# A decoder layer with a mixture of experts: two experts filled and one brought back by one-hot products

## The chip, the cores and the metric

The kernel runs on one core of a Trainium2 chip. The metric is device time in microseconds (us) of one execution. The core has a matmul engine (TensorE, PE in the rows), a vector engine (VectorE, DVE), a scalar engine (ScalarE, ACT), a general engine (GpSimd, POOL) and a synchronising engine (SyncE, SP) that here issues transfers. Each works through its own queue of instructions in order and waits on semaphores for the others.

## The reference

The input `x` has 8 batches of 128 tokens of 128 numbers. A layer norm and causal attention with 16 heads, then a layer norm and cross attention to a context of 77 tokens, are added to it. The last part is a mixture of 8 experts, on which this change works:

```
router_probs = softmax(x_flat @ gate_w.T)
top_k_probs, top_k_idx = top_k(router_probs, 2)      # then scaled to sum 1
for k in range(2):
    eid, ew = top_k_idx[:, k], top_k_probs[:, k]
    pos = (how many earlier tokens chose eid in round k)
    valid = pos < capacity                           # 160 per round
    disp[eid, pos] += x_flat where valid
    gate = silu(einsum('ecd,efd->ecf', disp, wi_gate)); up = einsum('ecd,efd->ecf', disp, wi_up)
    expert_out = einsum('ecf,edf->ecd', gate * up, wo)
    out += ew * expert_out[eid, pos] where valid
```

## The kernel before

**Stages.** The attention part runs in 32 steps `n` (a batch and four heads each). Around them, one **chain** of small steps for each batch b goes on: attention output `za`, `z` (two halves of a product with `ww_sb`), `stat2` (forms `x1` and its statistics), `rstd2`, a transpose `tr2`, scores `sc2` against the context, `min2`, `p2`, `trp2`, `o2`, `stat3` (forms `x2`), `rstd3`, `tr3`, router logits `lg`, `choice` (the two best experts), `ratio`, `xn3` (normalised rows), `pf` (a product that counts earlier tokens), `weights`, `slots` (a row number for each of the two choices) and `scatter`. The table `PLACE` sets at which quarter of a step each stands: a step of batch b stands at quarter `4 * (4 * b + 6) + PLACE[k]`. Within a quarter each engine does what falls to it, in order of b. So a table of numbers written by hand sets the order of all queues.

**Routing.** `scatter` sends the rows of a batch (128 numbers, a weight and a destination) with two indirect transfers from POOL to `disp` in device memory, to row `slot`. `xn3` of a batch waits in `chain_step` (L790) for the scatters of all batches before it. After the last one, SP loads the rows of each expert, 324 of them in 3 tiles of 108, into `dsp` (L347).

**Experts.** There are 8 experts of 4 quarters; step i of the loops at L617, L887 and L1151 is quarter i. In each, TensorE does gate and up products on rows split in a high and a low part (`split_mm`, three products of 324 columns each), ScalarE does Silu (`sg`) and the high part of `hT` (`hT_hi`), VectorE does `hT` and its low part (`hT_lo`). `down` follows 3 steps later into `oT`; `by_row` turns it back by rows, `weigh` multiplies with the weight into `eo` (two buffers, so expert e waits until the scatters of expert e - 2 have landed, L610), and POOL scatters `eo` to `pairs` with three indirect transfers (L481). The table `AT` sets where these stand: `weigh` of expert e in step 4 e + 7.

**Weights.** They too are split in two parts, `split_hi` on VectorE and `split_lo` on POOL, 24 pieces (three an expert). 18 stand in the attention steps, three between attention and experts, and three in the steps 1 to 3 of the experts.

**End.** When all scatters have landed, `y_sb` is loaded from `pairs` by four transfers of SP and ScalarE, VectorE adds both rows of each token to `x2`, and the result is stored. Products without a use stand at the start (8) and between attention and experts (23, L1149).

## Time and profile before

| | us |
|---|---|
| median of 3 runs | 239.16 |
| lowest and highest | 237.54 and 240.02 |
| time of the profiled execution | 239.65 |
| its span, first to last instruction | 237.8 |
| busy: TensorE | 201.9 |
| busy: ScalarE | 151.7 |
| busy: VectorE | 149.7 |
| busy: POOL | 135.8 |

The profile covers one execution. Busy times add up all instructions of an engine; instructions of TensorE overlap. An engine's share over the whole span says little here, as the stages have different limits.

### The profile page before, as it was taken

What the parts mean: (1) busy time and instruction counts of PE and PEld (TensorE: products, weight loads), DVE (VectorE), ACT (ScalarE), POOL (GpSimd) and SP (SyncE); (2) the same over time, 40 slices, a digit from 0 to 9 for tenths busy, and PEclk for the clock granted to TensorE, in tenths of its full rate; (3) what the DMA queues carried; (4) which work ended last, traced back from release to release, by engine and by line L of the source; (5) the groups of instructions that cost most, each with busy time, mean ns of one, the idle gap of its engine ahead of it and who ended that gap; (6) DMA issues with size and microseconds to landing.
All of it is one profiled execution on the core that took longest, in us unless ns stands there. A gap on an engine that the chain in (4) does not pass through costs nothing.

```text
span 237.8 us, 4717 instructions
## 1 busy us (share of the span) xinstructions
PE 201.9 (85%) x1353; PEld 162.2 (68%) x1353; DVE 149.7 (63%) x635; ACT 151.7 (64%) x508; POOL 135.8 (57%) x190
## 2 busy tenths in 40 slices
PE   5588999999997799999999697839699999999200
PEld 5566777877875677878767475727587999999100
DVE  1445966875996996866879656443198666666005
ACT  2478865979798479799797783220366887877200
POOL 3632344667789679756568877457442544555710
PEclk9999999999999999999999979755999999999855
DMA  6999500302121030400000040000600010100035
GB/s 200 340 304 231 142 1 3 101 33 91 45 88 71 12 122 25 132 24 3 1 22 4 24 132 14 11 22 24 199 30 0 27 26 20 29 28 14 23 92 180
DMA packets 15652, 17.19 MB, mean 72 GB/s; under 512 B 2318, under 2 KB 10673, under 8 KB 15628
## 3 DMA queue, kind: packets, MB, share of 16 engines
q1 hardware_dynamic: 13388, 13.81, 19.0%
q0 software_dynamic: 1664, 2.05, 2.9%
q10 hardware_dynamic: 576, 1.05, 1.3%
q8 instruction: 11, 0.18, 0.3%
q14 instruction: 13, 0.11, 0.1%
HBM read 11.93 MB, written 5.31 MB: 73 GB/s over the span
## 4 chain that ended last, share of the span: by engine, by line
PE 58%; DVE 13%; DMA 7%; issue 7%; POOL 7%; ACT 5%; POOLq 1%; SPq 1%; DVEq 0%; ACTq 0%
PE ps L970 10%; PE ps L925 8%; PE ps L927 7%; PE ps L926 7%; PE ps L1050 6%; PE ps L997 6%; PE ps L981 5%; DMA vw_sb<-v_w 3%; POOL dispatched_rows L456 2%; PE ps L1018 2%; POOL p_sb L465 2%; DVE hT L893 2%; DMA y_sb<-pairs 2%; DVE hT_lo L881 2%; PE ps L1065 1%
## 5 line engine op out<-in xcount | busy, mean ns | idle before, releaser
L465 POOL TENSOR_TENSOR p_sb<-p_sb,sinv 128x512 f32<-128x512 f32 x32 | 34.1, 1065 | 29.3 <-DVE sinv L711 29.2
L540 ACT ACTIVATE p_sb<-s_sb,smin 128x128 f32<-128x128 f32 x128 | 49.9, 397 | 0.5 <-DVE smin L702 0.5
L481 POOL DMA_INDIRECT pairs<-eo,dsp x24 | 23.8, 992 | 23.3 <-ACT eo L612 18.1
L970 PE MATMUL ps<-t_sb,xnT 128*128 128x512 f32 x64 | 34.8, 626 | 1.3 <-ACT t_sb L519 0.8
L702 DVE CUSTOM_DVE_ANT_0 s_sb<-ps,causal 128x128 f32<-128x128 f32 x128 | 29.5, 286 | 6.3 <-PE ps L970 6.1
L925 PE MATMUL ps<-xnT_lo,A_hi 128*128 128x256 f32 x64 | 28.4, 444 | 1.6 <-DVE A_lo L682 1.3
L519 ACT COPY t_sb<-ps 128x512 f32<-128x512 f32 x32 | 18.6, 585 | 16.8 <-PE ps L927 16.2
L540 ACT ACTIVATION_READ_ACCUMULATOR p_sb<-s_sb,smin 128x1 f32 x128 | 24.9, 194 | 0.0
L893 DVE TENSOR_TENSOR hT<-ps,sg 128x324 f32<-128x324 f32 x32 | 15.8, 494 | 14.2 <-ACT sg L623 13.5
L456 POOL DMA_INDIRECT dispatched_rows<-rows,slot x16 | 17.0, 1059 | 8.8 <-issue 6.2
L981 PE MATMUL ps<-ident,p_sb 128*128 128x128 f32 x128 | 19.9, 279 | 2.0 <-POOL p_sb L465 1.9
L997 PE MATMUL ps<-pT_sb,v_sb 128*64 128x128 f32 x256 | 21.5, 290 | 0.0
L630 ACT CAST hT_hi<-hT 128x324 fp32r<-128x324 f32 x32 | 14.9, 465 | 9.3 <-DVE hT L893 8.9
L981 PEld LDWEIGHTS ps<-ident,p_sb 128*128 128x128 f32 x128 | 15.4, 144 | 6.3 <-POOL p_sb L465 3.9
L415 POOL TENSOR_TENSOR w_lo<-w_raw,w_hi 128x512 fp32r<-128x512 f32 x15 | 19.1, 1273 | 0.0
L881 DVE TENSOR_TENSOR hT_lo<-hT,hT_hi 128x324 fp32r<-128x324 f32 x32 | 18.0, 563 | 0.3 <-ACT hT_hi L630 0.3
L927 PE MATMUL ps<-xnT_hi,A_lo 128*128 128x256 f32 x64 | 18.0, 282 | 0.0
L926 PE MATMUL ps<-xnT_hi,A_hi 128*128 128x256 f32 x64 | 18.0, 281 | 0.0
L925 PEld LDWEIGHTS ps<-xnT_lo,A_hi 128*128 128x128 f32 x64 | 12.1, 190 | 8.4 <-issue 7.9
L1050 PE MATMUL ps<-ww_sb,yT_sb 128*128 128x128 f32 x128 | 17.3, 293 | 0.0
L997 PEld LDWEIGHTS ps<-pT_sb,v_sb 128*64 128x64 f32 x256 | 13.6, 138 | 4.8 <-issue 3.3
L1050 PEld LDWEIGHTS ps<-ww_sb,yT_sb 128*128 128x128 f32 x128 | 16.7, 210 | 0.0
(166 smaller groups left out, 532.5 us busy)
## 6 DMA issues: line engine op xcount, KB each, us to landing
w_raw<-wgT SPq DMA_DIRECT2D x8, 256.0 KB, 2.8
w_raw<-wuT SPq DMA_DIRECT2D x8, 256.0 KB, 3.3
w_raw<-wdT SPq DMA_DIRECT2D x8, 256.0 KB, 3.8
dispatched_rows<-blank SPq DMA_DIRECT2D x3, 438.8 KB
dsp<-dispatched_rows SPq DMA_DIRECT2D x8, 164.5 KB
pairs<-blank SPq DMA_DIRECT2D x1, 1024.0 KB, 8.9
x_sb<-x SPq DMA_DIRECT2D x4, 128.0 KB, 4.2
qw_sb<-q_w ACTq DMA_DIRECT2D x2, 256.0 KB, 4.1
```

Of the source, the lines that this page charges most:

```text
L465: g.tensor_tensor(p_sb[:, n % 4, :, :], p_sb[:, n % 4, :, :], sinv[:, n % 4, :].unsqueeze(2).to_broadcast([P, GH, T]), ALU.mult) \
L481: pool.indirect_dma_start(out=pairs, out_offset=bass.IndirectOffsetOnAxis(ap=dsp[0:TILE, e, i, D + 1:D + 2].bitcast(I32), axis=0), in_=eo[ ...
L540: last = a.activation(p_sb[:, n % 4, h, :], s_sb[:, n % 2, h, :], ACT.Exp, bias=smin[:, n % 4, h:h + 1], scale=-1.0, accum_out=ssum[:, n % ...
L702: last = v.tensor_tensor_reduce(out=s_sb[:, n % 2, h, :], in0=ps[:, SC[n % 2], h * T:(h + 1) * T], in1=causal[:, :], scale=1.0, scalar=3e3 ...
L881: v.tensor_tensor(hT_lo[:, e % 2, f, :], hT[:, i % 2, :], hT_hi[:, e % 2, f, :].bitcast(F32), ALU.subtract).then_inc(S["h_lo_ok"], 1)
L925: mm(out_ap, w_hi_ap, m_lo_ap, start=start, stop=False)
L926: mm(out_ap, w_hi_ap, m_hi_ap, start=False, stop=False)
L927: return mm(out_ap, w_lo_ap, m_hi_ap, start=False, stop=stop)
L970: mm(ps[:, SC[n % 2], :], xnT[:, b, :], t_sb[:, t:t + GH // TH, :, b % 2, :].rearrange("p a h t -> p (a h) t"), start=True, stop=True).the ...
L981: last = nc.tensor.transpose(ps[:, PT, j * T:(j + 1) * T], p_sb[:, n % 4, j, :], ident[:, :])
L997: last = mm(ps[r:r + DV, YB, col:col + T], v_sb[:, b % 2, GH * g + j, :], pT_sb[:, n % 2, j, :], start=True, stop=True)
L1050: last = mm(ps[:, m, 0:D], yT_sb[:, b % 2, p, :], ww_sb[:, p, :], start=(p == 0), stop=(p == NP - 1))
```

## The change

**Experts 0 and 1** (`FILLED = 2`). Their rows of batches 0 to 5 go through device memory as before, but are loaded as soon as batch 5 has been scattered. The rows of the last two batches (`BY_HAND`) are brought to their places on TensorE: VectorE compares a row of numbers with each token's slot, which gives a one-hot matrix `oh_slot` for each expert, and a product of the batch's rows with it adds to the transposed rows (`fill`, `fill_batch`). Weights and destinations come by small products (`fill_found`), which `merge_found` puts in place in steps 1 to 3. In the scatter such rows go to a row without use.

**Expert 7** (`LAST`). Its hidden part isn't split; `down_last` gives rows directly, `weigh` follows, and instead of scatters 24 products with a one-hot matrix `to_token` (made by VectorE in steps 16 to 21 from `token`) bring the rows to their tokens, and VectorE adds them from PSUM to `x2`.

**Order.** `PLACE_6` moves batch 6's chain later, `PLACE_7` moves `za` of batch 7 one step (four quarters) earlier. Of the 23 products without a use 3 are left; 8 others stand between steps of the last chain (`KEEP`). The splits 18 to 22 stand in the steps 4, 6, 8, 10 and 12 of the experts; the last, of expert 7's down weights, is gone. Some small tiles of the attention part now lie in the storage of others.

```diff
-        WARM = (8, 23)
+        WARM = (8, 3)
+        KEEP = dict(z=1, tr2=1, sc2=3, trp2=1, o2=1, tr3=1)
         STEPS = range(-1, G + 3 + max(PLACE.values()) // 4)
+        PLACE_6 = dict(PLACE, stat2=5, rstd2=5, tr2=7, x1T=8, sc2=10, min2=10, p2=12, trp2=15, p2T=16, o2=19,
+                       stat3=20, rstd3=21, tr3=21, x2T=21, lg=23, choice=23, ratio=24, xn3=25, pf=25, weights=25,
+                       slots=26, scatter=27)
+        PLACE_7 = dict(PLACE, za=-2)
...
+            sp.wait_ge(S["scattered"], 2 * BY_HAND[0] * 16)
+            for e in range(FILLED):
+                sp.dma_start(held(e)[0:TILE],
+                             disp[e * SLOTS:(e + 1) * SLOTS, :].rearrange("(t p) r -> p t r", t=NT)) \
+                    .then_inc(rows_in[e], 16)
             sp.wait_ge(S["scattered"], 2 * B * 16)
-            for e in range(E):
-                sp.dma_start(dsp[0:TILE, e, :, :],
+            for e in range(FILLED, E):
...
+                            pool.wait_ge(S["wts_ok"], b + 1)
+                            g.tensor_copy(meta[:, b % 2, 0:2], rows[:, b % 2, :, D]).then_inc(S["meta_ok"], 1)
...
-            for i in range(CHUNKS, 3 * E):
+            for i in range(CHUNKS, SPLITS):
                 split_lo(i)
+            pool.wait_ge(S["u_ps"], 1)
+            g.iota(token[:, :, :], pattern=[[1, B], [B, T]], base=0, channel_multiplier=0,
+                   allow_small_or_imprecise_dtypes=True).then_inc(S["token_ok"], 1)
             pool.wait_ge(S["zeroed"], 16)
-            for e in range(E):
+            for e in range(LAST):
...
-                act.wait_ge(S["o_ps"], e + 1)
+                if e < LAST:
+                    act.wait_ge(S["o_ps"], e + 1)
                 if e >= 2:
                     act.wait_ge(added[e % 2], 16 * NT * (e // 2))
+                if e < FILLED:
+                    act.wait_ge(S["found_ok"], 1)
                 for i in range(NT):
-                    a.activation(eo[0:TILE, e % 2, i, :], ps[0:TILE, OUT_B, i * D:(i + 1) * D],
-                                 ACT.Copy, scale=dsp[0:TILE, e, i, D:D + 1]).then_inc(S["eo_ok"], 1)
+                    src = ps[0:TILE, OUT_B, i * D:(i + 1) * D]
+                    if e == LAST:
+                        act.wait_ge(S["last_ps"], i + 1)
+                        src = ps[0:TILE, LAST_B[i], 0:D]
+                    a.activation(eo[0:TILE, e % 2, i, :], src,
+                                 ACT.Copy, scale=held(e)[0:TILE, i, D:D + 1]).then_inc(S["eo_ok"], 1)
...
+                    link(v.tensor_tensor(slotf[:, :], relok[:, :], dump_row[:, b, :], ALU.add))
+                    for e in range(FILLED):
+                        for c, cols in enumerate((slice(0, CAP), slice(CAP, SLOTS))):
+                            last = v.tensor_scalar(oh_slot[:, b % 2, e, cols], iota_s[:, cols], float(e * SLOTS),
+                                                   slotf[:, c:c + 1], ALU.add, ALU.is_equal)
+                        last.then_inc(S["oh_slot_ok"], 1)
+                    link(v.scalar_tensor_tensor(out=relout[:, :], in0=slotf[:, :], scalar=float(FILLED * SLOTS),
+                                                in1=relok[:, :], op0=ALU.is_ge, op1=ALU.mult))
+                    v.tensor_tensor(slot[:, b, :], relout[:, :], dump_row[:, b, :], ALU.add) \
...
+                half = slice(b, b + B // 2)
+                v.tensor_scalar(to_token[0:TILE, i, half, :], token[0:TILE, half, :], dest_f[0:TILE, i:i + 1],
+                                None, ALU.is_equal).then_inc(S["to_token_ok"], 1)
...
+                    dst = hT[:, i % 2, :] if i < LAST * FC else h_last[:, i % FC, :]
+                    if i < LAST * FC:
+                        if i >= 2:
+                            dve.wait_ge(S["h_lo_ok"], i - 1)
+                    v.tensor_tensor(dst, ps[:, UP[i % 2], 0:SLOTS], sg[:, i % 2, :], ALU.mult) \
...
+                if ONE_HOT_AT <= i < ONE_HOT_AT + 2 * NT:
+                    one_hot((i - ONE_HOT_AT) // 2, (i - ONE_HOT_AT) % 2 * (B // 2))
                 if 1 <= i <= 3:
-                    split_hi(3 * (E - 1) + i - 1)
-
+                    merge_found(i - 1)
+                if i >= SPLIT_AT and i < SPLIT_AT + 2 * (SPLITS - CHUNKS) and i % 2 == SPLIT_AT % 2:
+                    split_hi(CHUNKS + (i - SPLIT_AT) // 2)
+            for i in range(B // 2):
+                dve.wait_ge(S["back_ps"], i + 1)
+                two = x2[:, 2 * i:2 * i + 2, :].rearrange("p b d -> p (b d)")
+                v.tensor_tensor(two, two, ps[:, BACK[i], 0:2 * D], ALU.add).then_inc(S["back_ok"], 1)
...
+            def fill(e):
+                pe.wait_ge(rows_in[e], 16)
+                if e == 0:
+                    pe.wait_ge(S["pt_ok"], G)
+                else:
+                    pe.wait_ge(S["slot_ok"], B - 1)
+                for i in range(NT):
+                    mm(ps[:, DT_OF[e], i * TILE:(i + 1) * TILE], held(e)[0:TILE, i, 0:D], ident[0:TILE, 0:TILE],
+                       start=(i == 0), stop=False)
+            def fill_batch(e, b):
+                pe.wait_ge(S["oh_slot_ok"], FILLED * (b - BY_HAND[0]) + e + 1)
+                pe.wait_ge(S["xn3_ok"], b + 1)
+                last = mm(ps[:, DT_OF[e], 0:SLOTS], rows[:, b % 2, 0, 0:D], oh_slot[:, b % 2, e, :],
+                          start=False, stop=(b == B - 1))
+                if b == B - 1:
+                    last.then_inc(S["dT_ps"], 1)
+            def fill_found(e):
+                pe.wait_ge(S["meta_ok"], 2)
+                for i in range(NT):
+                    at = 4 * (e * NT + i)
+                    for b in BY_HAND:
+                        last = mm(ps[0:TILE, FOUND_B, at:at + 4], oh_slot[:, b % 2, e, i * TILE:(i + 1) * TILE],
+                                  meta[:, b % 2, :], start=(b == BY_HAND[0]), stop=(b == B - 1))
+                if e == FILLED - 1:
+                    last.then_inc(S["meta_ps"], 1)
...
+                    if b == B - 1 and k == "pf":
+                        for e in range(FILLED):
+                            fill(e)
                     chain_step(b, k)
+                    if b == B - 1 and k in KEEP:
+                        pe.wait_ge(S["min_ok"], G)
+                        for i in range(KEEP[k]):
+                            mm(ps[:, SC[0], :], split_w(0, 0, 0)[:, 0:P], split_w(0, 0, 0), start=True, stop=True)
...
+            def down_last(f):
+                pe.wait_ge(w_in[LAST % 2], 48 * (LAST // 2 + 1))
+                pe.wait_ge(S["h_ok"], LAST * FC + f + 1)
+                for i in range(NT):
+                    if f == 0 and i == NT - 1:
+                        pe.wait_ge(S["oT_ok"], LAST)
+                    last = mm(ps[0:TILE, LAST_B[i], 0:D], h_last[:, f, i * TILE:(i + 1) * TILE],
+                              w_raw[:, LAST % 2, 2, f * D:(f + 1) * D], start=(f == 0), stop=(f == FC - 1))
+                    if f == FC - 1:
+                        last.then_inc(S["last_ps"], 1)
...
+            for e in range(FILLED):
+                fill_batch(e, BY_HAND[0])
             for i in range(WARM[1]):
-                mm(ps[:, PT, :], split_w(0, 0, 0)[:, 0:P], split_w(0, 0, 0), start=True, stop=True)
-            dispatch(0)
+                mm(ps[:, SC[0], :], split_w(0, 0, 0)[:, 0:P], split_w(0, 0, 0), start=True, stop=True)
+            for e in range(FILLED):
+                fill_batch(e, B - 1)
+            for e in range(FILLED):
...
+            pe.wait_ge(S["h_ok"], E * FC)
+            pe.wait_ge(S["eo_ok"], NT * E)
+            pe.wait_ge(S["to_token_ok"], 2 * NT)
+            for i in range(B // 2):
+                for b in (2 * i, 2 * i + 1):
+                    for j in range(NT):
+                        last = mm(ps[:, BACK[i], b % 2 * D:(b % 2 + 1) * D], to_token[0:TILE, j, b, :],
+                                  eo[0:TILE, LAST % 2, j, :], start=(j == 0), stop=(j == NT - 1))
+                last.then_inc(S["back_ps"], 1)
```

**TensorE, around the last attention step** (L997 before, L1156 after: `attend`). Before, `attend(31)` is followed by batch 6's logits, both halves of batch 7's product with `ww_sb`, batch 6's `pf` and batch 7's `tr2`, `sc2`, `trp2`:

```order
L997 MATMUL ps<-pT_sb,v_sb 64x128 [waits proj_ok,pt_ok]
L997 MATMUL ps<-pT_sb,v_sb 64x128 x3
L1072 MATMUL ps<-gw_centred,x2T 128x8 [waits x2T_ok]
L1050 MATMUL ps<-ww_sb,yT_sb 128x128 [waits gw_ok,slot_ok,vo_ok,y_ok]
L1050 MATMUL ps<-ww_sb,yT_sb 128x128 x3
L1050 MATMUL ps<-ww_sb,yT_sb 128x128 [waits y_ok]
L1050 MATMUL ps<-ww_sb,yT_sb 128x128 x3
L1079 MATMUL ps<-oh,before 128x16 [waits taken_ok,oh_ok]
L1081 MATMUL ps<-taken,ones_b 128x16
L1055 MATMUL ps<-ident,x 128x128 [waits x1_ok]
L1058 MATMUL ps<-qk,bq_bc 128x77 [waits x1T_ok]
L1062 MATMUL ps<-ident,p 77x128 [waits p2_ok]
```

After, in the same place (`vw_sb` and `wkT_sb` now hold what were `vo` and `p2T`; `wq_sb` holds `p`, `woT_sb` holds `x2T`):

```order
L1216 MATMUL ps<-ww_sb,yT_sb 128x128 [waits gw_ok,slot_ok,vo_ok,y_ok]
L1216 MATMUL ps<-ww_sb,yT_sb 128x128 x3
L1156 MATMUL ps<-pT_sb,v_sb 64x128 [waits proj_ok,pt_ok]
L1156 MATMUL ps<-pT_sb,v_sb 64x128 x3
L1228 MATMUL ps<-ident,wq_sb 77x128 [waits p2_ok]
L1216 MATMUL ps<-ww_sb,yT_sb 128x128 [waits y_ok]
L1216 MATMUL ps<-ww_sb,yT_sb 128x128 x3
L1202 MATMUL ps<-w_hi 128x512 [waits min_ok]
L1231 MATMUL ps<-vw_sb,wkT_sb 128x128 [waits p2T_ok]
L1221 MATMUL ps<-ident,x 128x128 [waits x1_ok]
L1202 MATMUL ps<-w_hi 128x512 [waits min_ok]
L1234 MATMUL ps<-ident,x 128x128 [waits x2_ok]
```

The first half of batch 7's product went ahead of `attend(31)`, and batch 6's `trp2`, `o2` and `tr3` now stand behind it, with products of `w_hi` between them.

TensorE goes on after with batch 7's `sc2`, three products without a use, batch 6's `lg` and `pf`, and only then batch 7's `trp2`:

```order
L1224 MATMUL ps<-qk,bq_bc 128x77 [waits x1T_ok]
L1202 MATMUL ps<-w_hi 128x512 [waits min_ok]
L1202 MATMUL ps<-w_hi 128x512 x2
L1238 MATMUL ps<-gw_centred,woT_sb 128x8 [waits x2T_ok]
L1245 MATMUL ps<-oh,before 128x16 [waits taken_ok,oh_ok]
L1247 MATMUL ps<-taken,ones_b 128x16
L1228 MATMUL ps<-ident,wq_sb 77x128 [waits p2_ok]
L1202 MATMUL ps<-w_hi 128x512 [waits min_ok]
L1231 MATMUL ps<-vw_sb,wkT_sb 128x128 [waits p2T_ok]
```

Before, nothing of batch 6 stood between batch 7's `sc2` and `trp2`.

**VectorE, ahead of batch 7's `x2`.** Before, batch 6's `slots` end and batch 7's scores, `s2inv` and `x2` follow:

```order
L818 TENSOR_REDUCE pos<-prod 128x2
L820 TENSOR_TENSOR rel<-pos,sbase 128x2 [waits sbase_ok,dve_step]
L821 SCALAR_TENSOR_TENSOR relok<-pos,rel 128x2 [waits dve_step]
L823 TENSOR_TENSOR slot<-relok,dump_row 128x2 [waits dve_step]
L770 SCALAR_TENSOR_TENSOR s_sb<-ps,rstd,ctxT_sb 128x77 [waits rstd2_ok,p2_ok,s2_ps]
L774 TENSOR_REDUCE s2min<-s_sb 128x1 [waits s2_ok]
L778 RECIPROCAL s2inv<-s2sum 128x1 [waits p2_ok]
L782 SCALAR_TENSOR_TENSOR x<-ps,s2inv,x 128x128 [waits s2inv_ok,o2_ps]
```

After, batch 6's `slots` with the comparisons stand directly ahead of batch 7's `x2`:

```order
L892 TENSOR_TENSOR rel<-pos,sbase 128x2 [waits sbase_ok,dve_step]
L893 SCALAR_TENSOR_TENSOR relok<-pos,rel 128x2 [waits dve_step]
L899 TENSOR_TENSOR slotf<-relok,dump_row 128x2 [waits dve_step]
L902 TENSOR_SCALAR oh_slot<-iota_s,slotf 128x160 [waits dve_step]
L902 TENSOR_SCALAR oh_slot<-iota_s,slotf 128x164
L902 TENSOR_SCALAR oh_slot<-iota_s,slotf 128x160
L902 TENSOR_SCALAR oh_slot<-iota_s,slotf 128x164
L906 SCALAR_TENSOR_TENSOR relout<-slotf,relok 128x2
L908 TENSOR_TENSOR slot<-relout,dump_row 128x2 [waits dve_step]
L854 SCALAR_TENSOR_TENSOR x<-ps,s2inv,x 128x128 [waits s2inv_ok,o2_ps]
```

What moved is all of batch 6's `slots`, from ahead of batch 7's scores to behind them.

**POOL, the scatter of batch 6 and batch 7's `rstd3`.** Before and after, the scatter stands ahead of it; after, batch 6's `weights` end later and have a copy more:

```order
L456 DMA dispatched_rows<-rows,slot 4640x130 [waits wts_ok,slot_ok,pool_step]
L456 DMA dispatched_rows<-rows,slot 4640x130
L423 TENSOR_SCALAR rstd<-mv 128x1 [waits ratio_ok,mv3_ok]
L424 TENSOR_TENSOR rstd<-rstd,minus_half 128x1 [waits pool_step]
L441 TENSOR_SCALAR denom<-ratio 128x1 [waits scattered,ratio_ok]
```

The next rows are those of after, in the same place:

```order
L499 TENSOR_TENSOR rows<-ratio,rows 128x1 [waits pool_step]
L503 COPY meta<-rows 128x2 [waits wts_ok]
L510 IOTA rows 128x2 [waits scattered]
L515 DMA dispatched_rows<-rows,slot 4640x130 [waits wts_ok,slot_ok,pool_step]
L515 DMA dispatched_rows<-rows,slot 4640x130
L479 TENSOR_SCALAR rstd<-mv 128x1 [waits ratio_ok,mv3_ok]
L480 TENSOR_TENSOR rstd<-rstd,minus_half 128x1 [waits pool_step]
```

Its place among POOL's rows is the same, but what it waits for (`slot_ok`) moved back on VectorE.

**POOL, from the last scatter of rows to the first of results.** Before:

```order
L456 DMA dispatched_rows<-rows,slot 4640x130 [waits wts_ok,slot_ok,pool_step]
L456 DMA dispatched_rows<-rows,slot 4640x130
L415 TENSOR_TENSOR w_later<-w_raw,w_later 128x512 [waits w_hi_ok] x6
L481 DMA pairs<-eo,dsp 2048x128 [waits eo_ok,zeroed]
L481 DMA pairs<-eo,dsp 2048x128 [waits eo_ok] x23
```

After:

```order
L515 DMA dispatched_rows<-rows,slot 4640x130 [waits wts_ok,slot_ok,pool_step]
L515 DMA dispatched_rows<-rows,slot 4640x130
L471 TENSOR_TENSOR w_later<-w_raw,w_later 128x512 [waits w_hi_ok] x5
L537 IOTA token 128x1024 [waits u_ps]
L543 DMA pairs<-eo,dsp_filled 2048x128 [waits eo_ok,zeroed]
L543 DMA pairs<-eo,dsp_filled 2048x128 [waits eo_ok] x5
L543 DMA pairs<-eo,dsp 2048x128 [waits eo_ok] x15
```

The five `split_lo` that are left wait for VectorE's steps 4 to 12, and `token` and all scatters of results stand behind them.

## Rows read from the trace of the kernel before

**Rows 1.** The page: span, TensorE and its granted clock in 40 slices.

```profile
span 237.8 us, 4717 instructions
PE   5588999999997799999999697839699999999200
PEclk9999999999999999999999979755999999999855
```

**Rows 2.** The chain that ended last, at the hand-over: start us, us, what.

```profile
164.19 2.31 DMA dispatched_rows<-rows,slot
166.52 2.65 DMA dsp<-dispatched_rows
...
169.75 0.44 ACT dT_hi L597
...
170.76 0.41 PE ps L925
```

**Rows 3.** The same chain, at the end.

```profile
226.25 2.26 DMA pairs<-eo,dsp
228.58 3.73 DMA y_sb<-pairs
```

**Rows 4.** Timeline of ScalarE, steps 12, 15, 16 and 31.

```profile
190.15 0.46 ACT L623 ACTIVATE sg<-ps 128x324 f32<-128x324 f32 x1
...
194.99 0.88 ACT L612 ACTIVATE eo<-ps,dsp 108x128 f32<-108x128 f32 x3
...
196.11 0.46 ACT L623 ACTIVATE sg<-ps 128x324 f32<-128x324 f32 x1
...
218.17 0.43 ACT L623 ACTIVATE sg<-ps 128x324 f32<-128x324 f32 x1
```

**Rows 5.** Timeline of TensorE, end of attention and hand-over.

```profile
148.52 1.12 PE L997 MATMUL ps<-pT_sb,v_sb 128*64 128x128 f32 x8
...
150.02 2.94 PE L1050 MATMUL ps<-ww_sb,yT_sb 128*128 128x128 f32 x16
...
160.65 7.80 PE L1149 MATMUL ps<-w_hi 128*128 128x512 f32 x23
```

**Rows 6.** Timeline of TensorE, an earlier batch, 100 to 121 us.

```profile
110.67 1.95 PE L1050 MATMUL ps<-ww_sb,yT_sb 128*128 128x128 f32 x16
```

**Rows 7.** Timeline of VectorE, batch 7's chain.

```profile
157.72 0.35 DVE L782 SCALAR_TENSOR_TENSOR x<-ps,s2inv,x 128x128 f32<-128x128 f32 x1 [1.54 <-PE ps L1065]
...
159.59 0.17 DVE L798 MAX8 top<-ps 128x8 f32<-128x8 f32 x1 [0.97 <-PE ps L1072]
...
160.44 0.41 DVE L791 TENSOR_SCALAR rows<-x,mv,rstd 128x256 f32<-128x256 f32 x1
...
161.72 0.16 DVE L823 TENSOR_TENSOR slot<-relok,dump_row 128x2 int32<-128x2 f32 x1
```

**Rows 8.** Timeline of POOL, scatters of batches 6 and 7.

```profile
156.99 0.96 POOL L456 DMA_INDIRECT dispatched_rows<-rows,slot  x1 [0.30 <-issue]
158.71 0.23 POOL L423 TENSOR_SCALAR rstd<-mv 128x1 f32<-128x1 f32 x1 [0.76 <-DVE mv L744]
...
162.64 1.24 POOL L456 DMA_INDIRECT dispatched_rows<-rows,slot  x1 [1.01 <-DVE slot L823]
```

**Rows 9.** Timeline of POOL and VectorE, splits in the experts' steps.

```profile
176.76 1.28 POOL L415 TENSOR_TENSOR w_later<-w_raw,w_later 128x512 fp32r<-128x512 f32 x1 [0.77 <-DVE w_later L835]
...
177.01 1.38 DVE L881 TENSOR_TENSOR hT_lo<-hT,hT_hi 128x324 fp32r<-128x324 f32 x1
...
178.32 0.41 DVE L835 CAST w_later<-w_raw 128x512 fp32r<-128x512 f32 x1
...
181.18 0.48 DVE L881 TENSOR_TENSOR hT_lo<-hT,hT_hi 128x324 fp32r<-128x324 f32 x1
```

**Rows 10.** Timeline of POOL, first and third scatter of expert 6.

```profile
219.79 0.99 POOL L481 DMA_INDIRECT pairs<-eo,dsp  x1 [2.08 <-ACT eo L612]
...
222.37 0.99 POOL L481 DMA_INDIRECT pairs<-eo,dsp  x1 [0.30 <-issue]
```

129 lines of the change are left out of this document (103 added, 26 removed).

## The prediction

> **What bounds the kernel now.** I read the page first: a span of 237.8 us in which TensorE is busy in nearly every slice, except for a dip three quarters of the way and the last three slices [rows 1]. Those two holes are what the change works on, so I followed the chain that ended last through them, and then the timelines of the engines around them.
>
> The first hole is the hand-over from routing to the experts. The last batch's chain ends in its second scatter, issued at 164.19 and landed 2.31 us later; the reload takes 2.65, and the experts' first product starts at 170.76 [rows 2]. The second hole is the end: the last scatter of expert 7 (226.25, 2.26), then the load of the pairs (228.58, 3.73), which the adds wait for [rows 3]. Between them (170.76 to about 218) TensorE sets the pace: ScalarE's Silu of step 12 starts at 190.15 and that of step 16 at 196.11, so four steps, one expert, cost 5.96 [rows 4].
>
> I write b6 and b7 for batches 6 and 7, and step i for quarter i of the 32 quarters of experts. The sum is made against the profiled run (span 237.8, time 239.65), 0.49 above the median of 239.16; I take that off at the end by applying the difference to the median. A change of under 1% (2.4 us) is about what a measurement of this kernel can't tell from none.
>
> **Part 1, b7's first half-product goes ahead of the last attention step.** TensorE was waiting there anyway: `attend(31)` starts at 148.52, and the 16 pieces of L1050 fill 150.02 to 152.96 [rows 5]. Eight of them leave the path. In a window at full clock 16 take 1.95, so 0.12 each, and here 2.94, so 0.18 each [rows 5, 6]: 1.0 to 1.5 gained. I take 1.5, the local row.
>
> **Part 2, b6's chain is moved later, into b7's.** Now b6's choice, rows and slots stand in the queues between b7's steps. After b7's `x1` (about 151.3) VectorE does b6's `x2`, then b7's scores; TensorE runs b6's transpose, three products without a use and b6's logits, ending near 154.0, an estimate. Then VectorE does b6's choice, rows and slots; for b7 before they went from 159.59 to 161.88 (161.72 + 0.16), 2.3 [rows 7], and b7's `trp2` may pass on TensorE only after the choice. New are `slotf` (0.2), four one-hot comparisons and two more small operations (0.3). A comparison has 160 columns; the nearest row is L791, 256 columns in 0.41, so 0.23 from start to start: 0.9 for four. That is 154.0 + 2.3 + 1.4: b7's `x2`, which stands behind all this, starts near 157.7. Before it started at 157.72 [rows 7]. **The 1.5 us of part 1 are gone again.**
>
> Worse, b6's scatter now lies late too. Before, its second issue began at 156.99, ahead of b7's `rstd3` at 158.71, and cost b7 nothing [rows 8]. Now slots(6) are ready at 157.7; from slot to issue it was 161.88 to 162.64, 0.76; the second issue comes 1.55 after the first (162.64, 164.19) and lands 2.31 later [rows 2, 8]. So 157.7 + 0.76 + 1.55 + 2.31 = 162.3. b7's normalised rows (L791) wait for `scattered` of all earlier batches and for `rstd3`, which POOL does behind both issues. They started at 160.44 [rows 7] and now start at 162.3: **1.9 lost**.
>
> **Part 3, experts 0 and 1 without the round trip.** From 162.3: rows and slots as from 160.44 to 161.88, 1.4 [rows 7] with `slotf` in the place of the last, 0.2 for its wait and two comparisons 0.5 bring expert 0's one-hot to 164.4. The filling product is fp32 over 324 columns; four passes over columns, by L1050's 128 columns in twice 0.12 [rows 6], give 0.6: 165.0. Then ScalarE's copy 0.44 and VectorE's 0.51 as at 169.75 to 170.76 [rows 2]: the operands of expert 0 stand at 166.1. But TensorE still has the fill of expert 1 (0.6) and the 12 small products of `fill_found`, of two pieces each. The nearest row is again L1050, whose pieces load 128 columns of fp32 weights: 24 x 0.11 = 2.6. First product at 165.0 + 0.6 + 2.6 = 168.3 rather than 170.76: **2.5 gained**. Its bounds: 4.6 if `fill_found` hides behind the copies (start at 166.1), and below nothing if the clock is at its half level (the second rival). The rows of experts 2 to 7 are ready later (slot near 165.2, + 0.76 + 1.55 + 2.31 + 2.65 = 172.5), but expert 2's are wanted only in step 4, near 174.5: hidden by 2 us. The loads of experts 0 and 1 wait only for the scatters up to b5's, which lie ahead of b6's at 156.99 in POOL's queue [rows 8] also before; they are in long before 164.
>
> **Part 4, the splits of the last weights move into the experts, and POOL's queue with them.** Before, three of six stood in the hand-over. Each `split_lo` that meets `hT_lo` stretches it from 0.48 to 1.38 [rows 9]. Now five meet it, in steps 4 to 13, every other step; a pair of steps then costs VectorE some 3.3 (two `hT`, two `hT_lo`, one split at 0.41 a start, 0.9 of stretch, a `dT_lo`) against 2.98 from TensorE, but before three came in a row. Net 0.7 lost.
>
> The larger thing is the order on POOL. The scatter of expert 0 now stands behind `split_lo` number 22, whose VectorE half is in step 12, and behind `token`. From Silu(12): 2.2 until that split is done (Silu, `hT`, `hT_lo`, `dT_lo` and the split, each about as long as the split's 0.41), 1.28 for POOL's half [rows 9], about 1.2 for `token` (1024 elements written; I take the 512 read and written in 1.28 as its size), 0.2 to issue, 2.58 until the third issue starts (219.79 to 222.37) and 2.26 to land [rows 3, 10]: 9.7. ScalarE wants it for `weigh(2)` 4.84 after Silu(12) (190.15 to 194.99) [rows 4], and everything of ScalarE queues behind it. **A stall of 4.8 us** on ScalarE in step 15. TensorE has two steps in hand: without the stall it would begin step 18 about 2.45 after Silu(16), with it 0.9 after, so 1.5 is absorbed: 3.3 lost, bounds 2 to 4.5. The comparisons for the last expert (512 columns, steps 16 to 21) lie on VectorE with 0.3 to hide in; only step 16, with two small operations more, sticks out: 0.8 lost.
>
> **Part 5, the last expert.** Its down product is fp32 against raw weights: 24 pieces of 0.11, 2.7, but `oT`, its copy and the turn back by rows go. The last Silu starts at 218.17 [rows 4], when TensorE has all else behind it; with 2.7 and some 0.7 for the three `eo`, and 0.2 of waits, they are ready near 221.7; 48 pieces of 0.11 bring everything back by 227.0, the four adds by 227.5. What ends the tail is then expert 6's scatter: third issue 222.37 [rows 10], + 2.26 + 0.07, so the load of the pairs starts at 224.7 rather than 228.58: **3.9 gained**. The 5.3 us of products back are hidden under the load (ends 228.4); at half clock they would end near 232 and take the gain away.
>
> **The sum.** -2.5 (hand-over) + 0.7 (splits) + 3.3 (stall) + 0.8 (step 16) - 3.9 (tail) = -1.6. With the z product's range and half of the bound of `fill_found` as a small pull I keep **-1.8**: span 236.0, and 239.16 - 1.8 = **237.4**. Own range 235.2 to 239.2.
>
> **Rival 1, the stall is not there or b6 doesn't hold b7** (faster). If `token` is short and VectorE runs ahead of my count, or if b6's slots end 2 us sooner, 3.5 more come off: 237.4 - 3.5 = 233.9. For it: my count of part 2 is a sum of many short waits, and the rows of before show b7's chain idle on every engine. Against: the order of the queues is fixed, and 9.7 against 4.8 is a wide gap. Chance 0.27.
>
> **Rival 2, the clock** (slower). Before, TensorE stood at 0.50 until the 23 products without a use (from 160.65) [rows 5] had run for some 5 us: the clock row has two slices of 5, from 154.6 to 166.5, and 9 from there [rows 1]. Of them 3 are left, with 8 more spread through the chain. If the clock is at 1.2 GHz when the fills come, fills and `fill_found` take 3.2 more and the first steps 0.8 more: 237.4 + 4.0 = 241.4. It decides between the last fill of b6 and that of b7, where TensorE waits 1 to 2 us. The fp32 fills themselves keep the engine busy, which speaks against. Chance 0.18. The Trainium skill ("TensorE: Matmul & The Clock Gate", What's actually happening) says that the default state is throttled and that activity releases it. That is the direction of rows 1 too.
>
> **Rival 3, `fill_found` costs next to nothing.** Then expert 0 starts when its operands stand, at 166.1, and 2.2 more come off: 235.2. For it: each piece streams only 4 columns. Against: each loads its own 108 columns of fp32 weights. Chance 0.15. The same page of the Trainium skill (Wait — 56ns, not 53.3ns?) has about 25 ns as the least from start to start of small products; by that alone the 24 pieces would be 0.6, which is this rival. No row of this trace has fp32 pieces that short.
>
> **Chances.** Main case 0.40, rival 1 0.27, rival 2 0.18, rival 3 0.15. Faster by over 1% (under 236.8): rivals 1 and 3 and a tenth or so of the main case's low end, less their own misses: 0.45. Slower by over 1% (over 241.5): half of rival 2: 0.10. Within 1%: 0.45. The range takes in rivals 1 and 3 and most of rival 2: 232.8 to 241.6.
>
> **What would show it.** In the trace of after: b7's `x2` near 157.7 (part 2); b7's rows waiting on the scatter (1.9); expert 0's first product near 168.3 with 2.6 of small products ahead of it; `eo` of expert 2 waiting some 4.8 us on a DMA, POOL never idle before it; one load of pairs starting about 4 us nearer to the last Silu. I am wrong if POOL's queue is clear by step 12, if b6's slots don't stand ahead of b7's `x2`, or if the products back outlast the load.

## The result, and the profile after

The changed kernel takes 244.69 us (median of 4 runs, 242.72 to 245.53) against 239.51 for the kernel before (4 runs): ratio 1.022, interval 1.013 to 1.031. In a second set of rounds it took 244.54 against 237.56, ratio 1.027 (1.020 to 1.034). The forecast was 237.4: it had the sign wrong, and the time lies 3.1 above the end of its range (241.6). Every ratio here is of fast runs alone (those less than 1.5% above the fastest of their kernel in a set of rounds), while the medians are of all runs. The profiled run took 245.53, of which the span is 243.4. The page, as in [rows 1]:

```profile
span 243.4 us, 4925 instructions
...
PE 216.4 (89%) x1436; PEld 176.7 (73%) x1436; DVE 157.5 (65%) x662; ACT 149.7 (61%) x503; POOL 134.8 (55%) x197
...
PE   6888999999997799999999688779999984999870
...
PEclk9999999999999999999999887956799996799997
```

The deepest slice of the hole in the middle of TensorE's row, a 3 before, is a 7 now. A new hole stands at the 34th slice (the 4), with a clock of 6 there and 7 in the next slice, where there was 9.

I split the span at marks that both kernels have. Batch 7's `x1` is VectorE's first add of its chain, T0 the first expert product, and "load" the start of the load of pairs.

| stretch | before | after | difference | forecast |
|---|---|---|---|---|
| start to the first softmax reciprocal on VectorE | 18.91 | 19.64 | +0.73 | 0 |
| from there to b7's `x1` | 134.09 | 134.42 | +0.33 | -1.7 |
| `x1` to b7's `x2` | 4.72 | 6.10 | +1.4 | +1.7 |
| `x2` to b7's rows | 2.72 | 4.63 | +1.9 | +1.9 |
| rows to T0 | 10.32 | 7.00 | -3.3 | -4.3 |
| T0 to the last Silu | 47.41 | 54.53 | +7.1 | +4.8 |
| last Silu to the load | 10.41 | 7.74 | -2.7 | -3.9 |
| load to the end | 9.22 | 9.34 | +0.1 | 0 |

The sum is +5.6, the difference of the spans. The +0.73 at the start is no term of the change: two executions of one later kernel (e3_both, e12_both) have 19.09 and 20.91 there. VectorE's timeline answers to [rows 7] (start, duration, engine, line, what; in brackets the wait before and what ended it):

```profile
146.01 0.28 DVE L831 SCALAR_TENSOR_TENSOR x<-ps,x_sb 128x128 f32<-128x128 f32 x1
...
154.06 0.29 DVE L831 SCALAR_TENSOR_TENSOR x<-ps,x_sb 128x128 f32<-128x128 f32 x1 [4.39 <-PE ps L1216]
...
160.16 0.35 DVE L854 SCALAR_TENSOR_TENSOR x<-ps,s2inv,x 128x128 f32<-128x128 f32 x1
...
164.79 0.42 DVE L863 TENSOR_SCALAR rows<-x,mv,rstd 128x256 f32<-128x256 f32 x1 [1.84 <-DMA dispatched_rows<-rows,slot]
...
166.28 0.95 DVE L902 TENSOR_SCALAR oh_slot<-iota_s,slotf 128x160 f32<-128x160 f32 x4
...
169.70 0.50 DVE L960 TENSOR_TENSOR dT_lo<-ps,dT_hi 128x324 fp32r<-128x324 f32 x1 [2.21 <-ACT dT_hi L659]
```

146.01 and 154.06 are the `x1` of batches 6 and 7, 160.16 is b7's `x2`, 164.79 b7's rows. The bracket there is the wait that part 2 names, on b6's scatter. TensorE in the same place, which answers to [rows 5] and [rows 2]:

```profile
161.84 2.88 PE L1098 MATMUL ps<-ident,dsp_filled 108*128 108x108 f32 x12
...
164.61 2.51 PE L1105 MATMUL ps<-oh_slot,rows 128*128 128x324 f32 x4
166.44 1.95 PE L1339 MATMUL ps<-w_hi 128*128 128x512 f32 x3
168.19 1.55 PE L1105 MATMUL ps<-oh_slot,rows 128*128 128x324 f32 x4
169.58 2.35 PE L1116 MATMUL ps<-meta,oh_slot 128*108 128x4 f32 x24
171.79 0.40 PE L1053 MATMUL ps<-dT_lo,w_hi 128*128 128x324 f32 x1
```

The fills' 12 pieces take 2.88, 0.24 each: TensorE stands at half clock. The three products without a use (166.44, 1.95) end at about 168.2, and b7's filling products start behind them, though expert 0's one-hot stood at about 166.75 (two of the four comparisons, from 166.28). `fill_found` starts at 169.58 and ends near 171.8. All but `fill_found`'s are slower than in e1_pool, which had more of the clock (0.82 from 158 to 162, against 0.57) and has 2.29, 2.25, 1.12 and 1.36 for the first four rows.

The stall, as in [rows 4]; Silu(i) is the Silu of step i. ScalarE, then POOL, whose queue is the cause:

```profile
196.92 0.43 ACT L694 ACTIVATE sg<-ps 128x324 f32<-128x324 f32 x1
201.88 0.89 ACT L683 ACTIVATE eo<-ps,dsp 108x128 f32<-108x128 f32 x3 [4.52 <-DMA pairs<-eo,dsp_filled]
...
202.99 0.46 ACT L694 ACTIVATE sg<-ps 128x324 f32<-128x324 f32 x1
```

```profile
195.49 1.04 POOL L537 IOTA token<- 128x1024 f32 x1
196.72 1.09 POOL L543 DMA_INDIRECT pairs<-eo,dsp_filled  x1 [0.20 <-issue]
...
199.45 0.99 POOL L543 DMA_INDIRECT pairs<-eo,dsp_filled  x1 [0.30 <-issue]
```

The scatter of expert 0 is issued from 196.72, behind the last split and `token` (1.04). ScalarE stands in front of expert 2's `eo` until it has landed, 4.52 us. TensorE in the stall, and then the two windows behind it (the third number from the right is the granted clock):

```profile
204.03 0.64 PE L1053 MATMUL ps<-dT_lo,w_hi 128*128 128x324 f32 x1 [4.17 <-DVE hT L1012]
...
205.82 0.47 PE L1053 MATMUL ps<-hT_lo,w_hi 128*128 128x324 f32 x1
206.09 0.47 PE L1054 MATMUL ps<-hT_hi,w_hi 128*128 128x324 f32 x1
```

```profile
204.00:208.00 4.00, 3.96 (x15) 3.97 (x16) 3.93 (x11) 2.27 (x6) 3.08 (x4) 0.50 0.12 31
208.00:212.00 4.00, 4.00 (x25) 3.93 (x25) 2.85 (x8) 2.93 (x9) 1.55 (x3) 0.78 0.07 20
```

TensorE waits 4.17 us and comes back at a granted clock of 0.50, 1.2 GHz: 0.27 from product to product (205.82, 206.09), where 0.15 is usual at full clock (169.06 to 169.21 in e1_pool). The tail, the chain and then TensorE, as in [rows 3]:

```profile
230.89 3.15 DMA pairs<-eo,dsp
234.06 3.85 DMA y_sb<-pairs
237.94 0.43 DVE x L1033
```

```profile
230.33 5.60 PE L1369 MATMUL ps<-eo,to_token 108*128 108x128 f32 x48 [0.65 <-issue]
```

The products back take 5.60 and end at 235.9, under the load. But the last scatter takes 3.15 from issue to landing where it took 2.26 [rows 3].

### The profile page after: what moved, and what is told of

It is laid out like the page before. It is cut to its first block, busy times and chain, and to the rows that moved or that the text cites. A ratio compares the mean times of both kernels' runs of the same rounds, so it can differ in the third digit from the quotient of the medians.

```text
span 243.4 us, 4925 instructions
## 1 busy us (share of the span) xinstructions
PE 216.4 (89%) x1436; PEld 176.7 (73%) x1436; DVE 157.5 (65%) x662; ACT 149.7 (61%) x503; POOL 134.8 (55%) x197
## 4 chain that ended last, share of the span: by engine, by line
PE 63%; DVE 12%; POOL 7%; issue 7%; DMA 5%; ACT 3%; POOLq 1%; DVEq 0%; ACTq 0%
PE ps L1129 10%; PE ps L1053 8%; PE ps L1055 8%; PE ps L1054 7%; PE ps L1156 6%; PE ps L1216 6%; PE ps L1140 4%; PE ps L1177 2%; POOL dispatched_rows L515 2%; POOL p_sb L524 2%; DMA y_sb<-pairs 2%; PE ps L1046 2%; PE ps L1105 2%; DMA x_sb<-x 1%; DVE hT_lo L966 1%
## 5 line engine op out<-in xcount | busy, mean ns | idle before, releaser
L1012 DVE TENSOR_TENSOR hT<-ps,sg 128x324 f32<-128x324 f32 x28 | 13.8, 494 | 15.1 <-ACT sg L694 9.9
L543 POOL DMA_INDIRECT pairs<-eo,dsp x15 | 15.2, 1012 | 12.4 <-ACT eo L683 9.0
L1156 PE MATMUL ps<-pT_sb,v_sb 128*64 128x128 f32 x256 | 21.9, 294 | 0.0
L471 POOL TENSOR_TENSOR w_later<-w_raw,w_later 128x512 fp32r<-128x512 f32 x8 | 10.3, 1285 | 18.4 <-DVE w_later L920 18.4
L701 ACT CAST hT_hi<-hT 128x324 fp32r<-128x324 f32 x28 | 13.0, 466 | 11.9 <-DVE hT L1012 11.8
L1053 PE MATMUL ps<-dT_lo,w_hi 128*128 128x324 f32 x40 | 14.5, 363 | 4.2 <-DVE hT L1012 4.2
L1156 PEld LDWEIGHTS ps<-pT_sb,v_sb 128*64 128x64 f32 x256 | 13.9, 141 | 5.0 <-issue 3.6
```

Of the source, the lines that this page charges most:

```text
L471: g.tensor_tensor(split_w(1, e, k), w_raw[:, e % 2, k, :], split_w(0, e, k).bitcast(F32), ALU.subtract).then_inc(S["w_lo_ok"], 1)
L1053: mm(out_ap, w_hi_ap, m_lo_ap, start=start, stop=False)
L1156: last = mm(ps[r:r + DV, YB, col:col + T], v_sb[:, b % 2, GH * g + j, :], pT_sb[:, n % 2, j, :], start=True, stop=True)
```

## The experiments

"Changed" is the changed kernel. All medians come with their own runs of the kernel before. Executions of one kernel differ by up to 3%, and their granted clock goes with it: in one set the kernel before took 235.75 at a mean clock of 0.956, 239.0 at 0.942 and 242.81 at 0.922.

One kernel moves between sets of rounds, too: e3_both has a ratio of 0.996 (0.992 to 1.000) in one set and, as e12_both, 0.986 (0.981 to 0.991) in another. So a difference of 1% between sets shows nothing, and I compare stretches of the trace, at like clocks where there are such.

The column "clock" is the granted clock from 138 to 142 us, the end of attention. It doesn't tell of a second drop: from 148 to 152 the kernel before has 0.63 and 0.52, the changed one 0.58 and 0.57 (0.54 and 0.61 in e5_again); from 146 to 150 e1_pool has 0.72 and 0.50, e4_order 0.50 and 0.68, e16_zaback 0.50 and 0.67, each in stretches of 2 us. e14_memory has 0.50 from 150 to 152. All others have 1.00 from 146 to 152.

| run | median | of before | clock | reciprocal to `x1`(7) | `x1`(7) to T0 | first to last Silu | last Silu to load |
|---|---|---|---|---|---|---|---|
| before | 239.51 | 1 | 0.57 | 134.09 | 17.76 | 46.67 | 10.41 |
| changed | 244.69 | 1.022 | 0.57 | 134.42 | 17.73 | 53.67 | 7.74 |
| changed again (e5_again) | 244.54 | 1.027 | 0.58 | 134.59 | 17.59 | 53.56 | 7.64 |
| e1_pool | 238.30 | 1.000 | 1.00 | 133.12 | 16.21 | 48.18 | 8.03 |
| e2_place | 241.36 | 1.012 | 0.68 | 133.52 | 16.00 | 52.77 | 7.47 |
| e3_both | 235.51 | 0.996 | 1.00 | 132.09 | 16.11 | 48.17 | 7.64 |
| e12_both (e3_both again) | 237.37 | 0.986 | 0.74 | 133.19 | 16.49 | 48.78 | 8.03 |
| e4_order | 242.34 | 1.021 | 1.00 | 133.12 | 19.61 | 47.33 | 10.41 |
| e7_best | 235.98 | 0.991 | 0.57 | 133.36 | 15.53 | 48.19 | 7.79 |
| e8_noidle | 236.88 | 0.995 | 0.57 | 133.44 | 15.74 | 48.15 | 7.74 |
| e9_noza | 236.40 | 0.988 | 1.00 | 131.36 | 16.52 | 48.77 | 7.82 |
| e14_memory | 238.36 | 0.999 | 0.50 | 136.01 | 17.43 | 48.05 | 8.04 |
| e16_zaback | 241.19 | 1.016 | 1.00 | 132.10 | 16.52 | 52.83 | 7.78 |
| e11_best | 236.06 | 0.981 | 1.00 | 132.05 | 14.97 | 48.11 | 7.46 |
| e13_best | 233.58 | 0.983 | 1.00 | 131.43 | 14.92 | 48.16 | 7.39 |
| e17_confirm | 233.59 | 0.985 | 0.50 | 134.15 | 13.17 | 47.53 | 7.39 |
| e18_nokeep | 233.61 | 0.984 | 1.00 | 131.38 | 15.45 | 48.09 | 7.17 |

**POOL's queue (e1_pool).** The changed kernel, with the scatter of expert 0 ahead of three of the splits and of `token`.

```diff
-            for i in range(CHUNKS, SPLITS):
-                split_lo(i)
-            pool.wait_ge(S["u_ps"], 1)
-            g.iota(token[:, :, :], ...
-            for e in range(LAST):
+            for i in range(CHUNKS, CHUNKS + 2):
+                split_lo(i)
+            scatter_out(0)
+            split_lo(CHUNKS + 2)
+            pool.wait_ge(S["u_ps"], 1)
+            g.iota(token[:, :, :], ...
+            for i in range(CHUNKS + 3, SPLITS):
+                split_lo(i)
+            for e in range(1, LAST):
```

> The changed kernel with only the order of POOL's queue altered: the scatter of expert 0 is issued behind the splits 18 and 19 and ahead of 20 to 22, `token` goes between 20 and 21. Theory A (the stall of 4.52 us at the weighing of expert 2, and the half clock of TensorE behind it, are what makes the change slow): the stall is gone, the last Silu comes 4 to 6.5 us earlier than in the changed kernel (stall 3.3 to 4.5, products at half clock behind it up to 2), time near 239, that is 5 under the changed kernel's 244.7 and equal to the kernel before within 1.5. Rival B (the splits that meet `hT_lo` are the cost, and the stall only fills time that VectorE needs anyway): less than 2 us gained, above 242.7, and TensorE then waits for VectorE's `hT` in the stretch in which it waited for ScalarE.

238.30, level with the kernel before (interval 0.995 to 1.005). The stretch of the Silus is 5.5 shorter, and Silu(12) to Silu(16) takes 6.89 instead of 11.21. Theory A holds. The new order has a price of its own, on VectorE and POOL around step 11:

```profile
185.42 1.73 DVE L973 TENSOR_TENSOR hT_lo<-hT,hT_hi 128x324 fp32r<-128x324 f32 x1
...
188.38 1.41 DVE L973 TENSOR_TENSOR hT_lo<-hT,hT_hi 128x324 fp32r<-128x324 f32 x1
```

```profile
185.47 1.32 POOL L471 TENSOR_TENSOR w_later<-w_raw,w_later 128x512 fp32r<-128x512 f32 x1
186.71 1.06 POOL L549 IOTA token<- 128x1024 f32 x1
188.14 1.29 POOL L471 TENSOR_TENSOR w_later<-w_raw,w_later 128x512 fp32r<-128x512 f32 x1 [0.37 <-DVE w_later L927]
```

Split, `token` and split run on POOL one behind another, and beside them `hT_lo` takes 1.73 and 1.41 and a `split_hi` 0.98, against 0.48 and 0.42 alone: Silu(11) to Silu(12) takes 2.95, twice the usual step.

**Batch 6's chain (e2_place), and both (e3_both).**

```diff
-        PLACE_6 = dict(PLACE, stat2=5, rstd2=5, tr2=7, ...
+        PLACE_6 = PLACE
```

> The changed kernel with batch 6's chain put back at the places of all batches (batch 7's early half-product kept). Theory A (batch 6's scatter and its slots in the queues of batch 7 hold batch 7's rows and its x2): batch 7's rows no longer wait for a DMA (1.84 us there), its x1 comes 1 to 2 us earlier, and the first expert product starts at 168 to 170 rather than 171.8; time 2 to 3.5 under the changed kernel, near 242. Rival B (the attention end is late for the clock, not for the order): x1 and the first expert product move by under 1 us, time within 1 of 244.7. Rival C: batch 6's steps now meet the fills and POOL's work of attention as before, and what is gained at the scatter is lost in front of TensorE at half clock; first product at 171 or later.

> Both alterations together: POOL's queue as in the first, batch 6's chain at the old places. Theory A: the two gains add, 7 to 9 us under the changed kernel, near 237, thus 1.5 to 3 under the kernel before (its gain then is what the shorter tail leaves). Rival: they do not add, because with the routing ended earlier VectorE's splits and the later experts set the pace; then above 239.

241.36 (ratio 1.012, 0.999 to 1.025) and 235.51 (0.996, 0.992 to 1.000). In these same rounds e3_both is 2.8 under e1_pool, which is b6's chain, and 5.9 under e2_place, which is POOL's queue. The changed kernel ran in other rounds; from its 244.6 the medians give 3.3, 6.3 and 9.1 for both, so they add up, nearly, while by the ratios both together are 2.6 to 3.1%, of 238 us 6.3 to 7.4. b7's rows wait for no DMA any more. But where the time comes from is not where Theory A put it. From `x1` to T0, e3_both (16.11) is no shorter than e1_pool (16.21), although b7's rows start 8.1 rather than 10.7 after `x1`. The next wait had stood right behind the one removed. TensorE in e3_both:

```profile
158.22 2.87 PE L1103 MATMUL ps<-ident,dsp_filled 108*128 108x108 f32 x12
160.88 0.22 PE L1250 MATMUL ps<-oh,before 128*128 128x16 bf16 x1
...
167.29 0.40 PE L1058 MATMUL ps<-dT_lo,w_hi 128*128 128x324 f32 x1
```

and VectorE:

```profile
161.17 0.17 DVE L891 TENSOR_TENSOR prod<-ps,oh 128x16 f32<-128x16 f32 x1 [1.44 <-PE ps L1252]
```

The 12 filling pieces (2.87 at half clock) stand ahead of b7's `pf` in TensorE's queue, and VectorE waits 1.44 for `pf`. From 158.22 to T0 TensorE never waits. (In e1_pool the 12 pieces take 2.29, so a part of the 0.1 is clock.) What the old places do give is ahead of `x1`: 132.09 against 133.12. That goes with the clock: in all five traces with b6 late (changed, e5_again, e1_pool, e4_order, e16_zaback) TensorE waits twice in a row (1.25 and 0.89 in e1_pool, before 145.96), and the clock is at half behind it, so that the eight pieces of b7's first half-product take 2.08 in e1_pool and 1.13 in e3_both. That these waits bring the drop is not tested by itself. Of the 1.7 that e2_place gains on the changed kernel from `x1` to T0, 1.5 are clock: e1_pool, with the changed kernel's instructions up to T0, has them too.

**Order alone (e4_order).** The kernel before with the tables `PLACE_6` and `PLACE_7`, and no other edit.

```diff
-                    if 4 * (NG * b + NG + 2) + PLACE[k] == at:
+                    if 4 * (NG * b + NG + 2) + place_of(b, k) == at:
```

> The kernel before with one alteration: the order tables of the change (batch 6's chain late, batch 7's first half-product ahead of the last attention step), and nothing of the one-hot products or the tail. Theory A: batch 7's rows wait for batch 6's scatter as in the changed kernel, about 2 to 4 us slower than the kernel before, near 242.5, the first expert product near 173.5. Rival B: the order alone costs nothing (within 1 us), and the loss ahead of the experts comes with the one-hot comparisons and the filling products.

242.34, ratio 1.021 (1.010 to 1.032): the order by itself costs 2%. `x1` to T0 is 19.61 against 17.76, and the wait is there:

```profile
161.69 0.42 DVE L800 TENSOR_SCALAR rows<-x,mv,rstd 128x256 f32<-128x256 f32 x1 [1.55 <-DMA dispatched_rows<-rows,slot]
```

So with the round trip through memory left in place, b6's late scatter costs its full length (1.85 from `x1` to T0; forecast 1.9). With the fills in, most of it is covered by TensorE's own work (e3_both).

**The changed kernel once more (e5_again).**

> The changed kernel itself once more, in the same rounds as the next three kernels and the kernel before, so that differences between kernels of different rounds can be judged. Both theories: slower than the kernel before by about 5 us (244 to 245), the stall of 4.5 us at the weighing of expert 2 in every trace. If it comes within 2 us of the kernel before, the first comparison was the clock's scatter and not the order of the queues.

244.54 (ratio 1.027, 1.020 to 1.034), and Silu(12) to Silu(16) takes 11.23 again: the slowdown is real.

**What the filling is worth (e6_nofill, e14_memory).** From e3_both, `FILLED` at 0: experts 0 and 1 are dispatched through memory, with 23 products without a use. In e6_nofill expert 1's operands are read from the bank of the outputs, so expert 1 is not computed there; e14_memory reads the right one.

```diff
-    FILLED, BY_HAND = 2, [B - 2, B - 1]
+    FILLED, BY_HAND = 0, []
-        WARM = (8, 3)
+        WARM = (8, 23)
```

> From the version with both queues mended (235.5 us): experts 0 and 1 go through memory again like the others, with the 23 products without a use back, and nothing filled by one-hot products; the tail with the products back and the late splits stay. Theory A (the filling saves the round trip, as the first product at 167.3 against 170.8 says): first expert product at 169.5 to 171, time 2 to 3.5 above that version, near 238.3. Rival B (what the filling saves is given back by `fill_found`, by the operations of `merge_found` and by the clock): within 1 us of 235.5.

> From the version with both queues mended (235.5 to 237.4 in two sets of rounds): experts 0 and 1 go through memory like the others, 23 products without a use instead of 3, expert 1's operands from the bank where the transposes put them; the tail and the late splits stay. Theory A (the filling saves the round trip less its own 24 small products): from batch 7's x1 to the first expert product 17.5 against 16.1 us, so 1.4 us more, time 1 to 2 above the anchor. Rival B: within 0.7 of it.

238.52 and 238.36. From `x1` to T0 17.47 and 17.43 against 16.11: 1.3 saved by the filling in this form, 2.5 in the joined version below (14.92). The time doesn't show it: the ratios are 0.999 (0.993 to 1.005) and 0.996.

**Fills earlier, `token` first (e7_best).**

```diff
+                    if b == B - 1 and k == "trp2":
+                        fill(0)
                     if b == B - 1 and k == "pf":
-                        for e in range(FILLED):
-                            fill(e)
+                        fill(1)
```

> From the version with both queues mended (235.5 us): expert 0's filling transposes go ahead of batch 7's `trp2`, expert 1's stay ahead of `pf`; and `token` goes to the head of POOL's queue of the experts, ahead of split 18. Theory A (batch 7's `pf` stands 1.4 us behind 12 filling pieces, and `token` between two splits stretches three operations of VectorE in step 11 by 1.3): 1.5 to 2.5 us less, near 233.5. Rival B: TensorE at half clock makes the six pieces ahead of `trp2` late by as much as is gained behind, and VectorE is late by what the splits alone cost; within 0.7 of 235.5.

Both gains are in the trace, 0.6 for each where 1.4 and 1.3 were expected: `x1` to T0 15.53 against 16.11, Silu(8) to Silu(12) 6.96 against 7.51. The time, 235.98, shows neither: TensorE ran the first products at half clock (Silu(0) to Silu(4) 6.24 against 5.63). In front of the last fills stood the three products without a use.

**No products without a use (e8_noidle).**

```diff
-        WARM = (8, 3)
-        KEEP = dict(z=1, tr2=1, sc2=3, trp2=1, o2=1, tr3=1)
+        WARM = (8, 0)
+        KEEP = {}
```

> From the version with both queues mended (235.5 us): all products without a use behind attention are left out (the 8 between the steps of batch 7's chain and the 3 ahead of the last fills). Theory A (they keep or raise the clock): the clock is at 0.50 when the fills and the first expert products come, fill products and `fill_found` take up to twice as long, first product 1 to 3 us later, time 2 to 4 above, near 238.5. Rival B (they only stand in the way: the steps behind them start earlier without them): 0.5 to 1.5 below 235.5.

Theory A falls. 236.88 is 1.4 above e3_both, but in other rounds; against its own runs of before the ratio is 0.995 (0.990 to 0.999), e3_both's 0.996. `x1` to T0 is 0.4 shorter, and the fills raise the clock by themselves (granted clock third from the right):

```profile
158.00:162.00 4.00, 3.03 (x11) 2.45 (x12) 1.85 (x10) 0.68 (x3) 2.15 (x6) 0.50 0.11 35
162.00:166.00 4.00, 4.00 (x16) 3.13 (x16) 2.28 (x14) 0.00 (x0) 1.02 (x4) 0.56 0.00 0
166.00:170.00 4.00, 4.00 (x35) 3.74 (x34) 0.50 (x1) 2.05 (x3) 2.08 (x2) 1.00 0.12 37
```

**Early half-product undone (e9_noza, e16_zaback).** From e3_both and from the changed kernel:

```diff
-        PLACE_7 = dict(PLACE, za=-2)
+        PLACE_7 = PLACE
```

> From the version with both queues mended (235.5 us): batch 7's first half-product goes back behind the last attention step, where the kernel before has it; nothing else moves. Theory A (TensorE waited there and the eight pieces left the path, though for less than the 1.5 us forecast, since at full clock they take 0.12 each): from VectorE's first softmax reciprocal to batch 7's x1 0.6 to 1.2 us more, time 0.6 to 1.2 above the anchor of the same rounds. Rival B (TensorE fills the waits anyway): x1 and the time within 0.4 of the anchor.

> The changed kernel with one alteration: batch 7's first half-product back behind the last attention step. Theory A (TensorE did not wait in front of the last attention step, so the early half-product delays it by its own length and bares the copy behind it): batch 7's x1 0.5 to 1 us earlier from the start of attention, time the same as the changed kernel's or up to 1 us less (243.5 to 244.7). Rival B (the forecast's part 1: the eight pieces leave the path): x1 0.6 to 1.5 later, time up to 1.5 more.

The sign of part 1 was wrong. `x1` comes 131.36 after the reciprocal without the early half and 132.09 with it, both at full clock; with batch 6 late, and a second drop of the clock in all three, 132.10 without and 133.12 with it (e16_zaback; e1_pool, e4_order). The table seems to speak against it: at a low clock from 138 to 142, e7_best and e8_noidle have 133.36 and 133.44 with the early half, e17_confirm 134.15 without. But that drop was longer in e17_confirm (0.70 from 142 to 146, where the others have 1.00). Counted from the last softmax reciprocal, which lies behind it, `x1` comes after 7.74 to 8.20 without the early half (e9_noza, e13_best, e17_confirm, e18_nokeep) and after 8.38 to 8.86 with it (the nine traces with b6 at the old places and full clock from 146 to 152). TensorE without it (e9_noza), then with it (e3_both):

```profile
147.01 0.33 PE L1239 MATMUL ps<-ident,x 128*128 128x128 f32 x1 [0.44 <-DVE x L859]
147.27 0.66 PE L1161 MATMUL ps<-pT_sb,v_sb 128*64 128x128 f32 x8
...
148.10 2.03 PE L1221 MATMUL ps<-ww_sb,yT_sb 128*128 128x128 f32 x16
```

```profile
147.37 0.33 PE L1239 MATMUL ps<-ident,x 128*128 128x128 f32 x1 [0.44 <-DVE x L859]
147.58 1.13 PE L1221 MATMUL ps<-ww_sb,yT_sb 128*128 128x128 f32 x8
148.64 0.66 PE L1161 MATMUL ps<-pT_sb,v_sb 128*64 128x128 f32 x8
...
149.98 1.16 PE L1221 MATMUL ps<-ww_sb,yT_sb 128*128 128x128 f32 x8 [0.37 <-ACT yT_sb L593]
```

Without it, `attend(31)` (the eight at 147.27) follows b6's transpose with no wait, and the first pieces of the 16 run while ScalarE copies what `attend(31)` gave. With it, eight pieces (1.13) push `attend(31)` from 0.26 behind that transpose to 1.27 behind it, and the copy is bared (0.37 of wait): the pieces behind start 1.34 rather than 0.83 after `attend(31)`. The pieces themselves save 0.87 (2.03 against 1.16): 1.01 + 0.51 - 0.87 = 0.65 of the 0.73 measured. The time doesn't decide: e16_zaback takes 241.19 (ratio 1.016, 1.002 to 1.029) against the changed kernel's 1.027 (1.020 to 1.034) in another set, and e9_noza can't be told from its anchor (0.988 and 0.986).

**The landing of the last scatter (e10_backlate, e15_useless).** From e3_both: the products back wait for it, and in the second 16 products without a use run meanwhile.

```diff
             pe.wait_ge(S["to_token_ok"], 2 * NT)
+            for i in range(16):
+                mm(ps[:, OUT_B, :], split_w(0, 0, 0)[:, 0:P], split_w(0, 0, 0), start=True, stop=True)
+            for i in range(2):
+                pe.wait_ge(added[i], 16 * NT * ((LAST + 1 - i) // 2))
```

> From the version with both queues mended: the 48 products that bring the last expert back wait until the last scatter of pairs has landed. Theory A (the last scatter's 3.04 to 3.44 us to landing, against 2.26 in the kernel before, is the price of the work beside it on TensorE or VectorE): the landing takes 2.3 again and the pairs' load starts 0.7 to 0.9 us earlier; the products (5.6 us) then outlast the load (3.9), so the end comes 0.5 to 1.2 us later than in the anchor. Rival B (the longer landing comes from something else, such as code or the place of the rows): it stays at 3.0 or more, and the end is 1.6 to 2.2 later.

> As the version in which the products back wait for the last landing, but with 16 products without a use (512 columns each) in the stretch in which TensorE waited. Theory A (any products of TensorE beside the last scatter lengthen its landing): the landing is 3.0 or more again. Rival B (it is these products, which read the last expert's `eo` and the comparisons, beside the scatter that reads the same tile): the landing stays at 2.3, the clock stays at full level, and the 48 products take 5.6 rather than 7.2, so that the end comes 1.6 us sooner than without the 16.

Medians 240.61 and 239.26 (the second 1.007 of before, 1.002 to 1.012): neither is a gain. The chain of e10_backlate:

```profile
220.15 2.30 DMA pairs<-eo,dsp
222.70 7.24 PE ps L1376 x48
```

2.30 with TensorE waiting, and at half clock the 48 products take 7.24. In e15_useless, POOL's last issue, the load behind it, and the chain on TensorE:

```profile
225.91 0.99 POOL L535 DMA_INDIRECT pairs<-eo,dsp  x1 [0.30 <-issue]
```

```profile
228.80 0.82 SPq L395 DMA_DIRECT2D y_sb<-pairs  x2
```

```profile
229.25 5.37 PE ps L1378 x48
```

225.91 to 228.80 is 2.89, with products that read nothing of the last expert: it doesn't take the tiles that the scatter reads, nor VectorE's adds, which in e3_both run in that stretch (VectorE is idle from 223 to 229 in e15_useless). That work on TensorE is the cause these two traces suggest, one execution each, and do not show. The scatter before the last takes 3.27 in the changed kernel and 3.28 in e3_both, but 2.27 in e6_nofill and 2.28 in e14_memory, beside the same products. The last takes 2.57 (e18_nokeep) to 3.46 (e14_memory) in the 16 traces with these products beside it, and beside expert steps single scatters took up to 3.40 in the kernels made from the changed one, with 2.58 the longest in the kernel before. What decides it is open.

**Steps joined (e11_best, e12_both as its anchor, e13_best, e17_confirm, e18_nokeep).** e11_best is e7_best with `WARM = (8, 0)` and `SPLIT_AT = 2` (three splits ahead of the scatter of expert 0); e13_best and e17_confirm have `PLACE_7 = PLACE` too; e18_nokeep has `KEEP = {}` as well.

> The anchor: the version with both queues mended once more, for the same rounds. Expected 235.5 within 0.7.

> From the version with both queues mended, `token` at the head of POOL's queue and fill 0 ahead of `trp2` (235.98 us): the 3 products without a use ahead of the last fills are left out (the 8 between the steps stay), and the late splits start at step 2 rather than 4, three of them ahead of the scatter of expert 0. Theory A (the three products at half clock put 1.4 us in front of the last fills; two splits fewer meet the scatter of expert 0 and steps 11 to 14): 1 to 2.5 us under the anchor, near 234. Rival B (without them the clock stays at half level through the fills of batch 7 and the first products, and what is gained ahead is lost behind): within 0.7 of the anchor.

> The version with all that has been found (POOL's queue, batch 6's chain at the old places, `token` at the head, fill 0 ahead of `trp2`, no products ahead of the last fills, late splits from step 2), and batch 7's first half-product back behind the last attention step. Theory A (the early half-product delays `attend(31)` and bares the copy of its result, 0.7 us at batch 7's x1): 0.3 to 1 us under the version with it (236.06 in other rounds), near 235, 1.5 to 2.5% under the kernel before of the same rounds. Rival B (the clock decides, and x1 0.7 earlier is lost in it): no difference.

> The joined version again, for five rounds. Expected 233.6 within 1, 1.5 to 2.5% under the kernel before; if it comes within 1% of it, the four runs of the first time had the clock's luck.

> The joined version without the 8 products without a use between the steps of batch 7's chain. Theory A (they hold the clock up): TensorE at 0.50 for longer ahead of the experts, first product 0.5 to 1.5 us later after batch 7's x1, time 0.5 to 2 above the joined version. Rival B (they don't change the clock and stand in front of nothing): within 0.5 of it.

The anchor came at 237.37, above what was expected, with a mean clock from 0.945 to 0.976 over its runs; e11_best at 236.06 (ratios 0.986 and 0.981: not told apart). Then 233.58 (0.960 to 1.006), 233.59 and 233.61. With five rounds the joined version is at 0.985 (0.980 to 0.991), faster than both kernels. It is not shown faster than e3_both, whose second ratio is 0.986; but the span of e13_best is 2.7 shorter than e3_both's: 0.4 at the start, 0.7 to `x1`, 1.2 from there to T0, 0.2 ahead of the load and 0.2 behind it. The 8 products between b7's steps make no difference to the time that could be seen. The page of e17_confirm:

```profile
span 231.7 us, 4918 instructions
...
PE 209.6 (90%) x1433; PEld 169.1 (73%) x1433; DVE 157.0 (68%) x662; ACT 149.1 (64%) x503; POOL 134.9 (58%) x197
...
PEclk9999999999999999999999985999999999999998
```

## Why the prediction was wrong, point by point

**Part 1 (early half-product, 1.5 gained) had the wrong sign.** "TensorE was waiting there anyway: `attend(31)` starts at 148.52" read a start as the end of a wait; [rows 5] has no wait in front of that row. Undone, `x1` comes 0.7 to 1.0 earlier. The 1.5 was also sized on 2.94 for the 16 pieces, which met a clock drop; in e9_noza they take 2.03.

**Part 2: b6's rows and slots ahead of b7's `x2`, right; the place where it ended, wrong.** One-hots 0.95 for four (forecast 0.9), `x1` to `x2` 6.1 (6.4), `x2` to rows 4.63 (4.6), the DMA as the wait. Not in the count: with b6 late, b7's `x1` comes 1.0 later as well (132.09 against 133.12), with TensorE's two waits and the half clock behind them. Together with part 1 that is +1.8 for the forecast's -1.7 (133.12 in e1_pool, 131.36 in e9_noza). The profiled pair shows +0.3 only, as the kernel before met a drop from 148 to 152 in its own profile.

**Part 3: `fill_found` right (2.35 for 24, 0.098 each; forecast 2.6), the clock missed.** Rows to T0 took 7.0, not 6.0. In e1_pool, with the same instructions up to T0 and more clock (mean 0.88 from 158 to 172, against 0.63), it took 5.5 (163.21 to 168.68). So the second rival came in part, but not as a jump: half clock stretched each piece, and the three products without a use, which I had not costed at all, held b7's fills for some 1.4. The 12 pieces of `fill` had no term either. In the changed kernel they are hidden, as b7's rows (164.79) wait for b6's scatter until after they end; in e3_both they are the next wait. Rival 3 is out. The Trainium skill ("TensorE: Matmul & The Clock Gate", Wait — 56ns, not 53.3ns?) has about 25 ns as the least from start to start of small products; here fp32 pieces with weights of their own take 98, and the measurement decides.

**Part 4: the stall was found, its cost was mis-sized.** 4.52 of wait against 4.8 forecast, on the engine, the step and for the reason named. But I let TensorE absorb 1.5 and stopped counting at its restart. TensorE waited 4.17. Silu(15) to Silu(16) took 6.07 against 1.63, so +4.4 for the forecast's 3.3 (bound 4.5): next to nothing was absorbed. And the half clock behind it cost another 1.5 (Silu(16) to Silu(31) 23.33, against 21.84 without the stall). The Trainium skill ("TensorE: Matmul & The Clock Gate", What's actually happening) says that the throttled state is the default and activity releases it; the windows of the changed kernel agree: 0.50 after the 4.17 us, 1.00 again from 212 on. The splits: Silu(12) to Silu(15) took 5.14 against 4.31, +0.8, and Silu(0) to Silu(12) 19.13 against 18.65, but 18.50 in e16_zaback, which had full clock there. So they cost 0.7, as forecast, and the rest is clock. Step 16: the 0.8 forecast is there (Silu(16) to Silu(18) 3.61 in e1_pool, 2.81 before), behind `dest_f` and the first comparison:

```profile
198.07 0.49 DVE L1007 TENSOR_SCALAR to_token<-token,dest_f 108x512 f32<-108x512 f32 x1
```

But 1.0 comes back in the steps after it (Silu(18) to Silu(31) 18.23 against 19.25), for which the sum had no term.

**Part 5: 5.6 of products back hidden under the load, right (forecast 5.3); the landing, wrong.** I took the 2.26 of [rows 3] over to a place where TensorE is now busy. It takes 3.15; how much of that is TensorE's work stays open (e10_backlate, e15_useless). The third issue also starts 4.57 behind the last Silu instead of 4.2. Together that is the 1.2 missed up to the load.

**Rival 1** said that without the stall and b6's hold 3.5 would come off. Undoing both gave 9 by the medians and 6.3 to 7.4 by the ratios, and a time of 235.5, not 233.9.

**The miss** (5.6 measured, -1.6 forecast): start 0.7, `x1` 2.0, less 0.3 for `x2`, rows to T0 1.0, stall and what follows 2.3, tail 1.3, together 7.0 of 7.2; the rest is rounding. The 0.7 of the start is no failed step, as said above. The range was too narrow because each bound was taken for its term alone: after a wait of TensorE a term for the clock behind it was missing everywhere.

## What to carry to other kernels

Before an instruction is moved ahead of another, look for a wait in front of that other one; a start time is not a wait, and the moved work may bare a copy that it used to cover. In a queue without reordering, a step added for a late need (`token`, the last splits) must stand behind what is needed first: here the order of five entries on POOL was worth 5.5 us in the experts' steps, more than the joined version gains in all (3.6). And a stall costs TensorE its length and then the clock behind it; price both.

## What the runs showed of the hardware

- One kernel's executions fall into groups by granted clock: before 235.75 to 242.81 us at 0.956 to 0.922, with identical code. From 138 to 142 us TensorE ran at 1.00 in some profiles and at 0.50 to 0.74 in others.
- An indirect scatter of 108 rows landed 2.30 us after its issue with TensorE waiting (e10_backlate), 2.89 after it beside 16 products without a use, and 2.57 to 3.46 after it as the last one beside the products back. In the kernel before, all 24 took 2.20 to 2.58.
- Clock came back during the fp32 fills alone (e8_noidle, 0.50, 0.56, 1.00 in successive 4 us): 11 products without a use were not needed for it.
- `hT_lo` beside POOL's split takes 1.2 to 1.7 instead of 0.48; the 1.7 is where a split follows a scatter's issue at once (185.47 in e1_pool; the same in e7_best and e13_best, where `token` stands elsewhere).
